# The last unit's second LayerNorm in two VectorE passes over a pre-summed residual, with statistics and store by halves

**Profile.** The page is one execution under the profiler, slowest core; times in us unless marked ns, Lnnn a source line. Parts: engine busy times, 40 slices in busy tenths (PEclk is TensorE's granted clock), DMA queues, the critical chain, the costliest instruction groups (busy, mean ns, idle before and its releaser), DMA issues.

```text
span 2790.3 us, 53432 instructions
## 1 busy us (share of the span) xinstructions
PE 2666.8 (96%) x16771; PEld 2393.1 (86%) x16868; DVE 2300.8 (82%) x8507; ACT 2147.7 (77%) x3982; POOL 1692.7 (61%) x2197
## 2 busy tenths in 40 slices
PE   3599999999999999999999999999999999999997
PEld 3488989898888898898888898989888998999997
DVE  6998888889888888888888888888988777777774
ACT  4588888878787878787878787878877776776774
POOL 5656655656766565666666665555666644544655
PEclk7699999999999999999999999999999999999999
DMA  6211122212222221212221212121223111111111
GB/s 206 89 65 50 65 76 65 71 61 86 84 95 69 67 73 52 80 65 82 80 96 60 80 65 77 57 79 50 97 80 99 54 52 52 35 52 52 50 63 53
DMA packets 118014, 201.34 MB, mean 72 GB/s; under 512 B 12736, under 2 KB 85472, under 8 KB 117728
## 3 DMA queue, kind: packets, MB, share of 16 engines
q1 hardware_dynamic: 117728, 197.87, 21.8%
HBM read 113.95 MB, written 83.89 MB: 71 GB/s over the span
## 4 chain that ended last, share of the span: by engine, by line
PE 70%; DVE 14%; POOL 7%; issue 5%; ACT 3%; DMA 0%; DVEq 0%; SPq 0%; POOLq 0%; ACTq 0%
PE bank L579 33%; PE bank L564 26%; PE ps_u L538 5%; DVE g_lo L927 3%; DVE st L901 3%; POOL xo L363 3%; PE ps_u L620 2%; PE ps_s L533 2%; POOL rs L1211 2%; POOL hb L363 2%; DVE ub L982 1%; DVE ub L1012 1%; PE ps_s L525 1%; DVE vb L896 1%; ACT g_hi L802 1%
## 5 line engine op out<-in xcount | busy, mean ns | idle before, releaser
L579 PE MATMUL bank<-w_hi,g_hi 128*128 128x256 f32 x3072 | 893.0, 291 | 18.9 <-DVE g_lo L927 18.2
L579 PE MATMUL bank<-w_hi,g_lo 128*128 128x256 f32 x3072 | 866.2, 282 | 0.0
L579 PE MATMUL bank<-w_lo,g_hi 128*128 128x256 f32 x3072 | 864.9, 282 | 0.0
L802 ACT ACTIVATE g_hi<-bank,b_eff 128x512 fp32r<-128x512 f32 x768 | 529.1, 689 | 433.1 <-PE bank L564 427.2
L927 DVE TENSOR_TENSOR g_lo<-bank,g_hi 128x512 fp32r<-128x512 f32 x768 | 517.5, 686 | 178.3 <-ACT bank L804 165.4
L564 PE MATMUL bank<-zt_hi,w_hi 128*128 128x512 f32 x1536 | 646.6, 421 | 6.9 <-DVE g_lo L927 3.6
L564 PE MATMUL bank<-zt_hi,w_lo 128*128 128x512 f32 x1536 | 607.1, 395 | 0.0
L564 PE MATMUL bank<-zt_lo,w_hi 128*128 128x512 f32 x1536 | 606.2, 395 | 0.0
L579 PEld LDWEIGHTS bank<-w_hi,g_hi 128*128 128x128 f32 x3072 | 579.9, 189 | 30.4 <-DVE g_lo L927 29.1
L579 PEld LDWEIGHTS bank<-w_lo,g_hi 128*128 128x128 f32 x3072 | 580.5, 189 | 0.8
L579 PEld LDWEIGHTS bank<-w_hi,g_lo 128*128 128x128 f32 x3072 | 579.6, 189 | 0.0
(11 more groups left out here) (96 smaller groups left out, 4251.4 us busy)
## 6 DMA issues: line engine op xcount, KB each, us to landing
xb<-x_scratch SPq DMA_DIRECT2D x88, 512.0 KB, 3.9
x_scratch<-xo SPq DMA_DIRECT2D x64, 512.0 KB, 4.7
xin<-in_x SPq DMA_DIRECT2D x38, 512.0 KB, 5.8
r_scratch<-elu_r SPq DMA_DIRECT2D x32, 512.0 KB, 3.0
xin<-r_scratch SPq DMA_DIRECT2D x32, 512.0 KB, 4.7
out<-xo SPq DMA_DIRECT2D x32, 512.0 KB, 3.3
m<-m_scratch SPq DMA_DIRECT2D x96, 128.0 KB, 3.8
x_scratch<-h SPq DMA_DIRECT2D x24, 512.0 KB, 2.9
```

The costliest lines, as they stand in the source:

```text
L579: mm = pe.matmul(y, g[:, c, r * P:(r + 1) * P], w[:, l, c, :], start=(c == 0 and n == 0), stop=(c == C - 1 and n == 2))
L802: act.activation(g_hi[:, c, :], block_in, ACT.Gelu, bias=bias).then_inc(g_hi_ready, 1)
```

**Starting point.**

| what | value |
| --- | --- |
| time, median of 3 runs | 2790.45 us (2789.67 to 2790.78) |
| the profiled execution | 2792.42 us, its span 2790.3 us |
| PE busy | 2666.8 us (96%) |
| DVE busy | 2300.8 us (82%) |
| ACT busy | 2147.7 us (77%) |
| POOL busy | 1692.7 us (61%) |
| 2770.00 to 2791.00 us of the span | PE busy 5.32 us, DVE 7.49, ACT 2.07, POOL 8.33 |

**Computes.**

```python
h = jnp.maximum(_layernorm(x, axis=-1), 0.0)
x = x + _L0_gnn_ref(h, adj, L0_gnn_W_fc, L0_gnn_W_attn)
h = jnp.maximum(_layernorm(x, axis=-1), 0.0)
x = x + _L1_gnn_ref(h, adj, ...)
# inside _L1_gnn_ref, for each layer l of 3:
    attn = jax.nn.softmax(scores, axis=-1)
    agg = jnp.einsum('bij,bjd->bid', attn, x)
    h = layernorm(x + agg, g1[l], beta1[l])
    ff = jax.nn.gelu(h @ W1[l] + b1[l], approximate=False) @ W2[l] + b2[l]
    x = layernorm(h + ff, g2[l], beta2[l])      # "second LayerNorm": (v - mean) * rsqrt(var + eps) * g2 + beta2
```

**Change tried.** In the last unit alone, VectorE takes statistics of each half of `vb` as soon as it is added. In step U it computes `(vb - mean) * g2` and then `that * rs + xin[0]`, one scalar_tensor_tensor a graph each, into `ub`. `xin[0]` holds the residual, loaded in step U - 1, to which GpSimd has added beta2 in step U - 1, ahead of the affine of unit U - 2. ScalarE has no part in it. The output leaves in two stores of 256 KB.

```diff
--- before.py
+++ after.py
@@ -252,6 +252,10 @@
         xo_scaled = sem("xo_scaled")
         xo_shifted = sem("xo_shifted")
         xo_ready = sem("xo_ready")
+        rest_in = sem("rest_in")
+        last_scaled = sem("last_scaled")
+        last_ready = sem("last_ready")
+        rest_ready = sem("rest_ready")
 
 
         masks0_ready = sem("masks0_ready")
@@ -462,11 +466,22 @@
                 if live(s - 2):
                     if s >= PER and live(s + 4) and layer(s + 4) == 0 and group(s + 4) % CH == CH - 1:
                         sp.wait_ge(h_out, 16 * st.nth0(group(s + 4) - CH))
-                    sp.wait_ge(xo_ready, st.nth(s - 2))
+                    if s - 2 == U - 1:
+                        sp.wait_ge(last_ready, 1)
+                    else:
+                        sp.wait_ge(xo_ready, st.nth(s - 2))
                     l, g = layer(s - 2), group(s - 2)
                     dst = pick(out_u, st, g) if l == L - 1 else pick(xs_u, st, (l + 1) * G + g)
-                    sp.dma_start(dst, xo[:, :, :]).then_inc(y_out, 16)
-                if live(s - 1) and layer(s - 1) == L - 1:
+                    if s - 2 == U - 1:
+                        sp.dma_start(dst[:, 0:2, :], ub[:, 0:2, :]).then_inc(y_out, 16)
+                        sp.wait_ge(last_ready, 2)
+                        sp.dma_start(dst[:, 2:4, :], ub[:, 2:4, :]).then_inc(y_out, 16)
+                    else:
+                        sp.dma_start(dst, xo[:, :, :]).then_inc(y_out, 16)
+                if s == U - 1:
+                    sp.wait_ge(h0_ready, G)
+                    sp.dma_start(xin[0][:, :, :], r_u[G - 1]).then_inc(rest_in, 16)
+                if live(s - 1) and layer(s - 1) == L - 1 and s < U:
 
 
                     sp.dma_start(xin[1][:, :, :], pick(r_u, st, group(s - 1))).then_inc(r_in, 16)
@@ -492,7 +507,7 @@
 
             steps(sp, body, {-4: first_weights, -3: lambda: raw_weights(1), -2: other_weights})
 
-            sp.wait_ge(y_out, 16 * U)
+            sp.wait_ge(y_out, 16 * (U + 1))
             sp.wait_ge(r_out, 16 * G)
             sp.wait_ge(h_out, 16 * (G - CH))
             sp.wait_ge(m_out, 16 * G)
@@ -737,7 +752,7 @@
                         normed(h0[v0 % 2], x_rows(v0), rs4, nm4, ACT.Relu).then_inc(h0_ready, 1)
 
                 def second_norm():
-                    if live(s - 1):
+                    if live(s - 1) and s < U:
                         act.wait_ge(nm2_ready, st.nth(s - 1))
                         if live(s - 2):
                             act.wait_ge(y_out, 16 * st.nth(s - 2))
@@ -1074,9 +1089,26 @@
 
                 def second_statistics():
                     if live(s - 1):
-                        dve.wait_ge(v_done, st.nth(s - 1, 2))
-                        statistics(vb, st2, st2_ready)
+                        if s < U:
+                            dve.wait_ge(v_done, st.nth(s - 1, 2))
+                            statistics(vb, st2, st2_ready)
                         dve.wait_ge(st2_ready, st.nth(s - 1))
+
+                def last_rows():
+
+                    dve.wait_ge(mv2_ready, U)
+                    for t in range(T):
+                        ins = dve.scalar_tensor_tensor(out=ub[:, t, :], in0=vb[:, t, :], scalar=mv2[:, t, 0:1],
+                                                       in1=g2_row[:, L - 1, :], op0=ALU.subtract, op1=ALU.mult)
+                    ins.then_inc(last_scaled, 1)
+                    dve.wait_ge(last_scaled, 1)
+                    dve.wait_ge(rest_ready, 1)
+                    dve.wait_ge(rs2_ready, U)
+                    for t in range(T):
+                        ins = dve.scalar_tensor_tensor(out=ub[:, t, :], in0=ub[:, t, :], scalar=rs2[:, t:t + 1],
+                                                       in1=xin[0][:, t, :], op0=ALU.mult, op1=ALU.add)
+                        if t % 2:
+                            ins.then_inc(last_ready, 1)
 
                 def second_variance():
                     if live(s - 1):
@@ -1115,6 +1147,12 @@
                         dve.wait_ge(ff2_done, st.nth(s - 1, T, 2 * r + 2))
                         dve.tensor_tensor(vb[:, 2 * r:2 * r + 2, :], ps_y[r].rearrange("p (t d) -> p t d", d=D),
                                           hb[(s - 1) % 2][:, 2 * r:2 * r + 2, :], ALU.add).then_inc(v_done, 1)
+                        if s == U:
+                            dve.wait_ge(v_done, 2 * U - 1 + r)
+                            for t in (2 * r, 2 * r + 1):
+                                ins = dve.bn_stats(st2[:, t, :], vb[:, t, :])
+                    if s == U:
+                        ins.then_inc(st2_ready, 1)
                 if v3 is not None and v3 < CH:
                     g_low(0)
                     sum_rows()
@@ -1167,7 +1205,9 @@
                     mask_sums(v1)
                 low_rows()
                 input_shift()
-                if live(s - 1):
+                if s == U:
+                    last_rows()
+                elif live(s - 1):
                     shift(st.nth, s - 1, mv2, rs2, nm2, rs2_ready, nm2_ready)
                 if only_middle(s):
                     first_biases()
@@ -1181,10 +1221,6 @@
                 elu_sums()
                 first_weights()
                 first_dots()
-                if s - 2 == U - 1:
-                    affine(dve, st, s - 2)
-                    residual(dve, st, s - 2)
-
             steps(dve, body, {-3: lambda: dve.wait_ge(aw_in, 16 * 2), -1: rows})
 
 
@@ -1306,6 +1342,9 @@
                         pool.wait_ge(dots_ready, st.nth(s + 3, 2 * T))
                     if v0 is not None:
                         pool.wait_ge(dots0_ready, st.nth0(v0, 2 * T))
+                    if s == U - 1:
+                        pool.wait_ge(rest_in, 16)
+                        by_graph(pool, xin[0], xin[0], lambda t: beta2_row[:, L - 1, :], ALU.add).then_inc(rest_ready, 1)
                     affine(pool, st, s - 1)
                     residual(pool, st, s - 1)
```

**Outcome.** New time over old: 0.9977, so close to no change.

| | before | after |
| --- | --- | --- |
| time, median | 2790.45 us (2789.17 to 2792.49, 11 runs) | 2784.53 us (2781.35 to 2787.02, 11 runs) |
| ratio to before | | 0.9977, 95% interval 0.9969 to 0.9984 |
| the profiled execution | 2792.42 us, span 2790.3 us | 2787.02 us, span 2785.2 us |
| last matmul starts, and ends | 2775.03, 2775.32 us | 2776.36, 2776.64 us |
| tail: start of the last `vb` addition to the end of the span | 2775.36 to 2790.3: 14.94 us | 2776.68 to 2785.2: 8.52 us |

The kernel became faster by 5.9 us, 0.21% by the medians; the interval allows 4.5 to 8.7 us. The span is given to 0.1 us, so a tail is good to about 0.1 us. It is 6.42 us shorter.

A forecast was written before the change was run, and what follows sets the result against it. TensorE was taken to bound nearly all of the kernel, the change acting only on the serial path behind the last matmul; 6.6 us there plus 0.3 us for the store made 6.9 us, giving 2783.5 us, range 2781.8 to 2785.6.

The forecast's parts named there:

- The predicted gain of 6.9 us: Behind the last matmul: 6.6 us from the last half being ready near 2780.5 against 2787.11, plus 0.3 us for the store.
- the norm, the wait in front of it and two passes: Last unit's serial path: loses the wait for xo, ScalarE's 2.07 us, one VectorE pass; a second runs during GpSimd's root.
- push the previous unit by about 0.5 us: GpSimd's 2.8 us sum fills 2.39 us idle before the previous unit's affine; its last sum ends near 2777.97, not 2777.47.
- this addition release the root of the last unit: Previous unit's last GpSimd sum, near 2777.97, not the variance near 2777.4, releases the root, which runs 2778.0 to 2779.05.
- The step that failed: Last unit: root ends at 2779.05, then one 1.43 us pass; halves ready near 2779.8 and 2780.5, against 2787.11 before.
- hidden beside the root: Last unit: VectorE's scaling by g2 runs while GpSimd makes the root, so this second pass leaves the path.
- 0.3 us for the halved store: End of span: the second store is half as large but shares queues with the previous unit's store; taken as 0.3 us.
- The queueing that the forecast feared between the stores: Queueing between stores, or instruction loading, loses 1.4 us of the 6.9; most of the 0.18 chance of "within 0.2%".
- half of the statistics ahead of the last matmul: Last unit: half of the 1.41 us of VectorE statistics moves ahead of the last matmul; the variance is done near 2777.4.
- The way to the other side: Late input to GpSimd's sum stalls GpSimd some 8 us before the previous unit's affine; gain lost, time 2791.5 us.

**Why the prediction was right, and where it was off.**

The main cause of the outcome: behind the last matmul only one serial path is left, and the change takes ScalarE's norm, the wait in front of it and two VectorE passes off it. The tail is the stretch from the start of VectorE's last addition into `vb`, right behind the last matmul, to the end of the span. In the traces it went from 14.94 to 8.52 us, 6.42 us less. With the wait for the previous store alone removed it was 13.75 us; with VectorE in ScalarE's place and three passes 10.76; with residual and beta2 summed ahead 9.27. The halved store brought 0.71 us more. The medians moved by 5.9 us (interval 4.5 to 8.7), which agrees with the tail's 6.42. In the four other kernels with several runs, too, the median moved by the tail's gain to within 0.7 us. What the change might do ahead of the tail was not measured by itself, but at 1,015 us of the span, before the first changed step, the two traces already stood 1.05 of their final 1.32 us apart.

- The forecast was 2783.5 us, in a range of 2781.8 to 2785.6, and faster by over 0.2% with a chance of 0.80. Measured were 2784.53 us, 0.21% faster, with an interval of 0.16% to 0.31%. That the median came out beyond 0.2% rests on 0.34 us, where the times of this one kernel scatter over 5.7 us: that much is luck. The predicted gain of 6.9 us was 0.5 us above the tail's and 1.0 us above the medians'.
- The forecast held that the gain lies in taking the norm, the wait in front of it and two passes off the path. That was right. The wait was worth 1.19 us: in the kernel before, the small shift ahead of the norm ended at 2779.39 and the norm began at 2780.62, a gap of 1.23 us, of which 0.04 us stay.
- The forecast had GpSimd's sum of residual and beta2 push the previous unit by about 0.5 us. That was right in size: GpSimd's last addition for that unit ended 2.66 us into the tail instead of 2.11, and when the sum was moved ahead of the previous unit's root, 2.20. Not only GpSimd's own time lay behind it: the previous unit's shift, a small operation on VectorE, took 0.70 us beside that sum and 0.16 us once the sum had been moved, so ScalarE's norm ended late too (at 2770.68, the sum at 2770.64; the multiply behind both began at 2770.76).
- The forecast had this addition release the root of the last unit. That was half of it. The root is behind it in order, but it also held VectorE's variance operation (`ve`), which took 0.76 us instead of 0.17 and ended 0.02 us after it. With that, VectorE's chain sets the end: the scaling pass ended at 2780.95, 0.32 us after the root.
- The step that failed is the sum that put the root 2.64 us into the tail and let one pass of 1.43 us follow it, so that the second store would be issued 5.14 us into the tail. It was issued after 5.99 us, 0.85 us later. Three terms make up nearly all of it. The root ended 0.26 us late, at 3.95 us instead of 3.69, of which 0.17 us is that it took 1.19 us beside the scaling pass. The scaling pass, which the forecast took to be hidden beside the root, ended another 0.32 us behind it, and the last pass waits for both. And a fused pass (scalar_tensor_tensor with a scalar for each row) took 1.67 us, with GpSimd idle too, where the tensor_tensor pass it was estimated from took 1.43.
- The forecast's 0.3 us for the halved store was too small by 0.4: from the last store's issue to the end of the span it was 2.53 us against 3.2, and with one store put back, 3.2 again. The queueing that the forecast feared between the stores did not show. The two errors have opposite signs, and this one hid nearly half of the other: the gain of the tail was missed by only 0.5 us.
- The forecast moved half of the statistics ahead of the last matmul but put no gain on it, because GpSimd's addition comes last there. That holds. They were moved (0.75 us instead of 1.41 in the tail), but with whole statistics put back the tail was 8.56 us against 8.52, a difference less than the tails are good to: with the halves, VectorE's variance operation lasted until GpSimd's addition had ended. With that addition ended 0.46 us earlier, the variance operation ended 0.45 us earlier.
- The way to the other side, residual data so late that GpSimd stalls, did not come. The load was issued at 2757.33 us, and GpSimd's sum began at 2767.80, right behind the root.

**What to carry to other kernels.**

When a change acts on a tail of 15 us in a run of 2,790, price it by the tail in the trace: its terms repeated from kernel to kernel to within about 0.1 us, while the times of one kernel scatter over 5.7 us. What leaves a serial path is worth its full length only if nothing beside it is just as long: halving the statistics freed 0.66 us of VectorE and the tail moved by less than 0.1 us, because GpSimd's addition, on which VectorE waited, ended at about the moment at which the whole statistics would have been through. Where GpSimd adds rows, keep the small VectorE operations of a critical chain clear of it, and give it extra work in an idle stretch before the chain rather than inside it.

**What the runs showed of the hardware.**

- VectorE's operations on 128x4 numbers waited for GpSimd's row operations (0.7 us each). The variance operation took 0.17 us alone, and 0.76 beside an addition, ending 0.02 us after it; with the addition ended earlier, 0.31 us, and 0.03 us after it. The shift took 0.16 us alone and 0.70 beside the sum. Not every small operation beside GpSimd is slowed: with a single store the variance operation took 0.17 us inside GpSimd's addition, and the first 128x256 operation behind it took 0.98 us instead of 0.47. The Trainium skill, "SBUF — State Buffer", section "Who interferes with whom", has it that a VectorE instruction with two SBUF inputs contends with a GpSimd instruction that reads SBUF, and that a tensor_scalar can do so too where it runs in a mode that uses both ports; the trace agrees, with 0.59 us more for the variance operation (a tensor_scalar) and 0.54 us more for the shift (two SBUF inputs).
- It goes the other way as well, by less: GpSimd's root took 1.02 us with VectorE idle and 1.18 to 1.20 us beside the scaling pass.
- A 512 KB store took 3.2 us from its issue to the end of the span, a 256 KB one 2.53 us behind another half. An estimate from the two: 0.67 us for the 256 KB, and 1.9 us that do not depend on the size. From issue to landing the profile gives medians of 2.8 and 2.1 us, by which 1.4 us would not depend on it. The Trainium skill, "DMA: Bandwidth & Descriptors", section "Anatomy of one DMA — SWDGE (gpsimd) path", gives about 2.0 us as the fixed part of a transfer that GpSimd issues; SyncE issued these stores, and no run here shows one from GpSimd.
- What makes the span's first 1,015 us differ by up to 3.5 us from one execution to the next, with the same instructions in them, stays open. Of the 1.05 us between the kernels before and after, 1.0 us arose between two stores of the loop that both have, at 206 and at 327 us, which lie 120.97 us apart before and 121.97 us after; from 200 to 300 us the granted clock was 0.98 before and 0.95 after. That points to the clock but was not tested.
